# Zeros beside v written behind the first k transfers, and one transfer for both heads' rows of maxima

## What was changed

GpSimd's memset of all zeros in `v_all` goes from the start to behind `first_k_stack` and is split in four, one for two batches each, with a semaphore `s_zeros` of its own, on which the value matmuls wait at the first unit of every second batch.

The two parts of the maxima go to rows 31 and 63 of each head instead of 62 and 63. The four rows of a pair are then 32 partitions apart, and one DMA fills them where there were two (L490). The query scores still read rows 0 to 61 (`QUERY_ROWS`), and these now have row 31 among them, which must be zero then. In the first three uses of the buffers it is, by the filling; for the last two batches, which reuse buffer 0, SP issues one more DMA that writes zeros in rows 31 and 95, in 64 pieces of 128 elements, ahead of the mask rows and parts. The counts of the waits on `s_mr`, `s_const` and `s_stack` follow.

```diff
--- before.py
+++ after.py
@@ -40,7 +40,9 @@
 PITCH = 8
 HEAD_ROWS = D * PITCH
 ROW_MASK = 55
-ROW_MAX = 62
+ROW_MAX = 31
+MAX_PITCH = 32
+QUERY_ROWS = 62
 STACK_DMAS = 2 * SLOTS + BC
 FIRST_DMAS = SLOTS + 1
 STACKS = 3
@@ -248,6 +250,7 @@
         s_fill_k = [sem(f"s_fill_k{c}") for c in range(STACKS)]
         s_fill_q = [sem(f"s_fill_q{c}") for c in range(STACKS)]
         s_words = sem("s_words")
+        s_zeros = sem("s_zeros")
         s_sig = sem("s_sig")
         s_cond = sem("s_cond")
         s_small = sem("s_small")
@@ -357,6 +360,9 @@
                     c = PIECES[e][0] // BC
                     if c >= STACKS:
                         sp.wait_ge(s_b, 2 * BC * G * (c - STACKS + 1))
+                        sp.dma_start(q_stack[ROW_MAX:C:HEAD_ROWS, c % STACKS, :, :],
+                                     zero_row[:, :].unsqueeze(1).to_broadcast([1, 2 * G * CH // C, C]))\
+                          .then_inc(s_stack[e], 16)
                     else:
                         ones_rows(c)
                         sp.wait_ge(s_fill_k[c], 1)
@@ -421,7 +427,6 @@
             nc.gpsimd.memset(zero_row[:, :], 0.0).then_inc(s_const, 1)
             heads = v_all.rearrange("p b t h w -> p (b t h) w")
             nc.gpsimd.memset(heads[:, :, D:VW], 1.0).then_inc(s_const, 1)
-            nc.gpsimd.memset(heads[:, :, VW:V_WINDOW], 0.0).then_inc(s_const, 1)
 
 
             def second_part(e, i):
@@ -470,6 +475,9 @@
                 third_part(1, i)
             for j in range(1, 3):
                 first_k_stack(1, j)
+            for c in range(NC):
+                window = heads[:, c * BC * KT * H:(c + 1) * BC * KT * H, VW:V_WINDOW]
+                nc.gpsimd.memset(window, 0.0).then_inc(s_zeros, 1)
             for k in range(HALVES):
 
                 pool.wait_ge(s_ad, drained(item("scores", 4 * k + 3, 1)))
@@ -485,10 +493,8 @@
                 pool.wait_ge(*((s_ad, drained(item("turn", k))) if k < RING_TURNS else (s_turned, k - RING_TURNS + 1)))
                 c, at = divmod(k // 2, BC)
                 q0 = 4 * (k % 2)
-                for r in range(2):
-                    first = r * HEAD_ROWS + ROW_MAX
-                    pool.dma_start(q_stack[first:first + 2, c % STACKS, q0:q0 + 4, at * N:(at + 1) * N],
-                                   max_rows[G * r:G * (r + 1), k % 2, :]).then_inc(s_mr[k % 2], 16)
+                pool.dma_start(q_stack[ROW_MAX:C:MAX_PITCH, c % STACKS, q0:q0 + 4, at * N:(at + 1) * N],
+                               max_rows[:, k % 2, :]).then_inc(s_mr[k % 2], 16)
                 if k < 3:
                     later_parts(k + 2)
                 if k == 0:
@@ -609,7 +615,7 @@
                 c, at = b // BC, (b % BC) * N
                 if u % G == 0 and (b < BC or b % BC == 0):
                     e = piece_of(b)
-                    pe.wait_ge(s_stack[e], 16 * (FIRST_DMAS if b < BC else STACK_DMAS))
+                    pe.wait_ge(s_stack[e], 16 * (FIRST_DMAS if b < BC else STACK_DMAS + (c >= STACKS)))
                     if b < BC:
                         pe.wait_ge(s_first_k[b], 16 * SLOTS)
                     if b % BC == 0 and c < STACKS:
@@ -619,7 +625,7 @@
                 scores = [ring_bank(item("scores", u, r)) for r in range(2)]
                 for t in range(KT):
                     for r in range(2):
-                        rows = slice(r * HEAD_ROWS, r * HEAD_ROWS + ROW_MAX)
+                        rows = slice(r * HEAD_ROWS, r * HEAD_ROWS + QUERY_ROWS)
                         mm = nc.tensor.matmul(scores[r][:, t * N:(t + 1) * N],
                                               q_stack[rows, c % STACKS, g, at + t * 128:at + (t + 1) * 128],
                                               k_stack[rows, c % STACKS, g, at:at + N], start=True, stop=True,
@@ -676,7 +682,7 @@
                 v = 2 * u
                 if u % 4 == 0:
                     k = u // 4
-                    pe.wait_ge(s_mr[k % 2], 32 * (k // 2 + 1))
+                    pe.wait_ge(s_mr[k % 2], 16 * (k // 2 + 1))
                 if u == 0:
                     pe.wait_ge(s_inv, 2 * NP)
                 if u == 1:
@@ -700,7 +706,9 @@
                 if t == 0:
                     pe.wait_ge(s_e, 4 * q + 4)
                     if q == 0:
-                        pe.wait_ge(s_const, 10)
+                        pe.wait_ge(s_const, 9)
+                    if quad == 0 and b % BC == 0:
+                        pe.wait_ge(s_zeros, b // BC + 1)
                     if quad == 0 and b >= 1:
                         pe.wait_ge(s_turned, 2 * b + 1 - RING_TURNS + 1)
                 for j in range(4):
@@ -940,7 +948,7 @@
 
             def turned(k):
                 act.wait_ge(s_turn, k - RING_TURNS + 1)
-                act.wait_ge(s_mr[k % 2], 32 * (k // 2))
+                act.wait_ge(s_mr[k % 2], 16 * (k // 2))
                 nc.scalar.activation(max_rows[:, k % 2, :], bank[0:2 * G, turn_bank(k), 0:2 * 64].bitcast(BF16),
                                      ACT.Copy).then_inc(s_turned, 1)
 
@@ -978,7 +986,7 @@
 
             def shifted_whole(c):
                 if c == 0:
-                    act.wait_ge(s_stack[NP - 1], 16 * STACK_DMAS)
+                    act.wait_ge(s_stack[NP - 1], 16 * (STACK_DMAS + 1))
                 act.wait_ge(s_xn2, c + 1)
                 for i in range(BC):
                     b = BC * c + i
```

## What the kernel has to compute

```python
def _adaln(x, c, ...):
    sc = silu(c)
    shift = sc @ shift_w.T + shift_b
    scale = clip(sc @ scale_w.T + scale_b + 1.0, 0.1, 10.0)
    norm = maximum(linalg.norm(x, axis=-1) * 128 ** -0.5, EPS)
    return x / norm * norm_w * scale[:, None, :] + shift[:, None, :]

def _attention(x, mask, ...):
    q, k, v = heads of x @ qkv_w.T
    attn = q @ k.T * 8 ** -0.5          # masked keys get -inf
    return softmax(attn) @ v @ proj_w.T + proj_b

def _mlp(x, ...):
    x1, x2 = split(x @ w1.T + b1, 2)
    return silu(x1) * x2 @ w2.T + b2

x = x + _attention(_adaln(x, ...), mask)
x = x + _mlp(_adaln(x, ...))
```

## The kernel as it stood

| | us |
|---|---|
| median of three runs | 184.6 |
| the profiled execution | 184.62 |
| its span, first to last instruction | 182.8 |
| TensorE busy (matmuls) | 152.2 (83%) |
| VectorE busy | 142.0 (78%) |
| ScalarE busy | 134.2 (73%) |
| GpSimd busy | 86.2 (47%) |
| start, until the first query scores | about 22.7 |
| attention loop | about 22.7 to 140 |
| MLP and end | about 140 to 182.8 |

### One profiled run, no edit

One profiled execution on the slowest core, in us unless ns is written; L12 is line 12 of the kernel. 1 busy time (PEld: TensorE's weight loads), 2 busy tenths in 40 slices (PEclk: granted clock), 3 DMA queues, 4 the chain that ended last, 5 costly groups with the idle time before them and its releaser, 6 DMA issues.

```text
span 182.8 us, 3686 instructions
## 1 busy us (share of the span) xinstructions
PE 152.2 (83%) x1312; PEld 78.4 (43%) x1312; DVE 142.0 (78%) x234; ACT 134.2 (73%) x251; POOL 86.2 (47%) x134
## 2 busy tenths in 40 slices
PE   7277976687896999989889897989789985998992
PEld 7076523352333343423332332332224863785870
DVE  8955699564896999988699887897232956987993
ACT  7216986214786989897799976999976699699550
POOL 8901950981867133454463774217200443554750
PEclk9957999957999999999999999999999999999999
DMA  4920646244520227342103012012120300010103
GB/s 112 269 114 18 206 131 172 62 117 114 168 79 0 65 64 220 109 139 75 47 2 110 12 63 59 5 59 59 62 59 4 95 20 2 0 57 0 57 4 115
DMA packets 15336, 14.28 MB, mean 78 GB/s; under 512 B 2718, under 2 KB 14422, under 8 KB 15318
## 3 DMA queue, kind: packets, MB, share of 16 engines
q1 hardware_dynamic: 13910, 13.12, 24.0%
q0 software_dynamic: 1408, 0.93, 1.9%
HBM read 4.34 MB, written 3.15 MB: 41 GB/s over the span
## 4 chain that ended last, share of the span: by engine, by line
PE 41%; DVE 17%; ACT 14%; issue 14%; POOL 9%; DMA 3%; SPq 0%; DVEq 0%; ACTq 0%; POOLq 0%
ACT p_exp L995 10%; PE bank L708 9%; PE bank L623 6%; DVE neg_max L1146 6%; POOL gated_lo L526 5%; PE bank L689 4%; DVE sig L1064 3%; PE bank L595 2%; PE bank L558 2%; PE bank L570 2%; DMA o_den<-o_rows 2%; PE bank L581 2%; PE bank L663 2%; PE bank L654 2%; POOL q_stack L490 2%
## 5 line engine op out<-in xcount | busy, mean ns | idle before, releaser
L1146 DVE TENSOR_REDUCE neg_max<-bank 128x2 f32<-128x512 f32 x128 | 81.8, 687 | 10.2 <-PE bank L623 9.2
L995 ACT ACTIVATE p_exp<-bank 128x512 f32<-128x512 f32 x128 | 69.2, 594 | 9.6 <-PE bank L689 8.4
L708 PE MATMUL bank<-p_exp,v_all 128*25 128x256 f32 x512 | 40.3, 388 | 0.6
L623 PE MATMUL bank<-k_stack,q_stack 62*128 62x256 bf16 x256 | 25.6, 276 | 9.4 <-DVE neg_max L1146 7.3
L526 POOL TENSOR_TENSOR gated_lo<-rs,gated_hi 128x512 fp32r<-128x512 f32 x14 | 18.2, 1303 | 28.5 <-ACT gated_hi L1020 27.3
L490 POOL DMA_DIRECT2D q_stack<-max_rows x32 | 17.7, 556 | 29.1 <-ACT max_rows L944 22.9
L689 PE MATMUL bank<-q_stack,k_stack 64*128 64x256 bf16 x256 | 25.4, 273 | 4.0 <-ACT p_exp L995 3.8
L623 PEld LDWEIGHTS bank<-k_stack,q_stack 62*128 62x128 bf16 x256 | 8.4, 94 | 34.6 <-DVE neg_max L1146 28.6
L689 PEld LDWEIGHTS bank<-q_stack,k_stack 64*128 64x128 bf16 x256 | 11.2, 95 | 12.2 <-ACT p_exp L995 7.8
L708 PEld LDWEIGHTS bank<-p_exp,v_all 128*25 128x25 f32 x512 | 9.4, 102 | 15.7 <-ACT p_exp L995 8.0
L758 PE MATMUL bank<-h_hi,w_parts 128*128 128x512 f32 x32 | 13.0, 407 | 1.6 <-DVE rs L1270 1.4
(11 more groups left out here) (117 smaller groups left out, 229.2 us busy)
## 6 DMA issues: line engine op xcount, KB each, us to landing
q_stack<-parts SPq DMA_DIRECT2D x18, 128.0 KB
k_stack<-parts SPq DMA_DIRECT2D x18, 128.0 KB
o_rows<-o_sb SPq DMA_DIRECT2D x8, 256.0 KB, 2.1
o_num<-o_rows SPq DMA_DIRECT2D x8, 128.0 KB, 2.5
o_den<-o_rows SPq DMA_DIRECT2D x8, 128.0 KB, 3.3
out_t<-o_num SPq DMA_DIRECT2D x8, 128.0 KB, 1.9
back<-back_w SPq DMA_DIRECT2D x1, 832.0 KB, 7.8
x_sb<-x_t SPq DMA_DIRECT2D x3, 256.0 KB, 5.3
```

What stands on the lines that cost most here:

```text
L623: mm = nc.tensor.matmul(scores[r][:, t * N:(t + 1) * N], q_stack[rows, c % STACKS, g, at + t * 128:at + (t + 1) * 128], k_stack[rows, c % ...
L708: mm = nc.tensor.matmul(bank[32 * j:32 * j + V_WINDOW, 6 + b % 2, half * N:(half + 1) * N], v_all[:, b, t, :, :].rearrange("p h w -> p (h ...
L995: nc.scalar.activation(p_exp[:, u % 4, par, :, :], bank[:, RING + v % RING, :].rearrange("p (t q) -> p t q", t=KT), ACT.Exp, scale=D ** -0 ...
L1146: nc.vector.tensor_reduce(out=neg_max[:, k % 2, :, par, g], in_=bank[:, n % RING, :].rearrange("p (t k) -> p t k", t=KT), axis=AX.X, op=AL ...
```

## A guess before measuring

No single engine was taken to bound throughout; the chain passes between TensorE, VectorE and ScalarE, so gains lie at the start and where GpSimd is late. 184.6 - 3.6 - 1.5 - 1.65 + 0.15 = 178.0 us, range 174.5 to 181.5.

## Timing with the edit

Change in run time: -3.4%.

The changed kernel takes 177.68 us, the median of four runs (177.05 to 179.7), against 184.39 us before in the same set: a ratio of 0.966 with a 95% interval of 0.958 to 0.975. A median takes in every run of its set, while a ratio here compares means and leaves out runs more than 1.5% above the fastest of their kernel. The profiled execution took 177.62 us, with a span of 175.8 us, 7.0 less than before.

The account below looks back on a forecast made before the run.

Parts of the forecast that it names:

- The release of `sig`: At the start, `sig` no longer held beside GpSimd's 3.70 us memset, so TensorE's L535 starts earlier: 3.6 us gained.
- L423 would have to end first: Step at the start: `sig` ends at about 5.94, after GpSimd's last remaining memset ends at 5.91.
- The clock at the start: TensorE's matmuls L558 to L570 run at the higher clock after less idling: 1.5 us gained, bounds 0 and 2.0.
- The rival in which the clock stays low: At the start, TensorE's clock stays low as late as now, without the 1.5 us: 179.5 us, chance 0.17.
- The zeros at no cost: Four memsets behind the first k transfers, 3.70 to 4.7 us, fit GpSimd's idle 4.70 us: term 0.
- The lock on the norm: The moved memsets hold VectorE's `norm` (L1103): 0 to 2.0 us, taken as 0; as a rival 180.0 us, chance 0.08.
- The merged transfer: One transfer of maxima instead of two shortens three TensorE stalls by 0.55 us each: 1.65 gained, bounds 0 and 2.5.
- elsewhere the saving is worth nothing: Step for the merged transfers: outside the three stalls GpSimd waits for its input, so earlier issues gain nothing.
- The zeroing of row 31: One more DMA on SP's queue delays the output loads ScalarE waits for: +0.15 us, from 0 to 1.0.
- The second low stretch: Rival: TensorE's low clock around L595 at 37.95 goes too, say 2.5 us more gained: 175.5 us, chance 0.18.
- The late landing: Rival: merged transfers landing beyond 2.95 us stall TensorE's L689 at some 14 halves; 186.5 us at 3.55, chance 0.05.

Follow-up runs that it names:

- g3: Changed kernel with half of the zeros put back in one memset before GpSimd's first wait; profiled execution 183.91 us, one run.
- g4: Changed kernel with all zeros in one GpSimd memset started as soon as `cond` is done; profiled execution 183.57 us, one run.
- e4: e3 with the zeroing of row 31 issued after the last piece's transfers; median 177.75 us, ratio 0.964 to the kernel before.
- g1: The whole changed kernel run again unaltered, six times; median 178.99 us, ratio 0.975 to the kernel before.
- e3: Changed kernel with GpSimd's weight split in half 9 waiting until VectorE's norm is done; median 178.94 us, ratio 0.979 to the kernel before.
- e1: Kernel before with only the zeros moved, the two transfers of maxima kept; 180.2 us, ratio 0.986.
- g2: e1 run again unaltered, six times; median 179.32 us, ratio 0.979 to the kernel before.
- e2: Changed kernel with the zeros back in one memset at the start, so only the transfers are merged; 185.08 us, ratio 1.010 to the kernel before.
- f3: Changed kernel plus 18 filler matmuls on the constant where TensorE waits for VectorE; median 181.85 us, no ratio on record.
- f1: Kernel before plus 18 filler matmuls on the constant where TensorE waits for VectorE; median 185.8 us, ratio 1.014.

## Looking back

### Why the prediction was right, point by point

The forecast of 178.0 us was 0.3 above the first median, the range of 174.5 to 181.5 holds both medians, and the direction was right. The sum came out so because of its largest terms, and also because two effects that it left out, 1.27 less and 1.21 more, cancel. That they cancel is luck: the second is a cost that the prediction didn't see, and the first a rival that it had left out of the sum.

- *The release of `sig`, 3.6 us.* Right in cause, by g3 and g4, and short by 0.6: it measured 4.20. The step that failed is that L423 would have to end first (5.91 by the earlier trace rows). `sig` ends at 5.30, while L427 of the changed kernel is still running and L429 is still to come. The weights `front` were there by 5.2, as said: they landed 3.1 us after their issue again. The row of L541's load (5.86) names their DMA, but TensorE waits for `cond` ahead of that load (L540), and `cond` ends at 5.58 + 0.17 = 5.75; so some 0.6 us of room is left.
- *The clock at the start, 1.5 us.* The segment to the first maxima is 1.57 shorter in the profile. Over the profiles with the zeros moved it is 11.87 to 13.77 us, g4 aside, where `mask_sb` was held, so the term is 0 to 1.7 from profile to profile, as its bounds had said. The rival in which the clock stays low is what e4 (13.72) shows: its twelve matmuls on the constant take 2.77 us, as before. Its granted clock reads 1.00 all the same, from the start to 32 us, so in this stretch the durations tell the level and that column doesn't.
- *The zeros at no cost.* Right: 3.80 us in an idle time of which 1.25 is left, more than the "under 1" said, since the four memsets took the lower price.
- *The lock on the norm, 0 to 2.0, taken as 0.* Right: L1111 at 22.17 takes 0.68 us in the midst of the memsets of 19.06 to 22.86. Its one long run (1199 ns, where it was 1202) starts at 15.05, ahead of the zeros. By the Trainium skill, SBUF — State Buffer, section "Who interferes with whom", a VectorE instruction with two SBUF inputs is held by a GpSimd instruction that reads SBUF and not by one that only writes; this row, which the trace of before didn't have, agrees, and so does L1185, which was held beside L522 with its two inputs.
- *The merged transfer, 1.65.* The issues cost 0.58 us, 0.5 less than two, and the three waits shrank by 0.50, 0.60 and 0.60, as said; the segments show 0.12 (0.3 to 0.5 where both have the zeros moved, g1 and e3 against e1 and g2), 0.52 and 0.52. The step that failed is the sentence that elsewhere the saving is worth nothing: in half 9 GpSimd starts its split 0.5 us sooner behind the issue, on top of VectorE's norm, and that cost 1.2 us in three profiles (after, g1, g4) and 1.9 to 2.0 in three more in which the clock fell behind it (e2, g3, f3). Before, the norm ended just as the split began. So the net of this term, put at 1.65, is about nothing. The prediction asked what the moved memset would hold, and not what an earlier GpSimd would.
- *The zeroing of row 31, +0.15.* Not borne out: ScalarE's wait is longer by 0.4 us, but e4 and e1 have the same wait.
- *The second low stretch, a rival of 2.5.* Partly so: 1.27 in the profile, and anything from 18.5 to 23.5 us between the profiles. The clock goes with the spread of the times: in g1 the three runs with a mean granted clock of 0.99 took 177.5 to 178.6 us, and the three at 0.95 to 0.97 took 179.4 to 180.9. In which stretch it fell is known for the profiled run alone, so it isn't shown that this stretch is what moves the medians.
- *The late landing.* It didn't come: the source view of L496 has `DMA to landing us min/median/max: 1.7/2.2/2.9`, under the 2.95 us from which it would have cost anything, if only just at its maximum.

### What to carry to other kernels

A short VectorE instruction that takes microseconds while GpSimd writes or reads SBUF may be held and not slow; two ends that agree are the sign, and changing the length of GpSimd's work is the test. Moving GpSimd's work pays if the new place has no VectorE instruction of a kind that it holds; that GpSimd is idle there is not enough (g4). Saving time on an engine off the path also shifts everything behind it, so look at what each shifted instruction will then lie beside. Where the clock moves by itself, compare segments of the profile and not only medians.

### What the runs showed of the hardware that was not expected

- A single-input VectorE instruction from SBUF to SBUF was held although its row starts before the memset's: L1079 in g4 starts at 5.66, the memset at 5.87, and VectorE goes on at 9.70. The norm at L1185 starts 0.14 us before L522 and is held too. But GpSimd was not idle at either start: in g4 a smaller memset (L429, 5.39 to 5.94) ran into the large one, and ahead of L522 it was issuing a transfer (L496, 85.68 to 86.26). So by the rows alone starting before the holder's own row doesn't save an instruction; whether starting ahead of all of GpSimd's work would is not tested.
- Without the large memset `sig` got through at 5.30, 0.02 us behind the end of one of GpSimd's smaller memsets (`ones_row`, 4.76 + 0.52 = 5.28) and with two more to come. Its 0.84 us are still long beside the 0.15 of `gain` at L1094, of the same shape, so it may have been held a little there too (not tested). With the large memset it was held from 4.46 on, in all four profiles that have the whole or the half of it there (before, e2, f1, g3), although the memset's row begins at 5.8. Why isn't settled.
- The clock fell to 1.2 GHz for a few microseconds in stretches that differ from run to run, also in the attention loop and the MLP, and fillers in one place moved the low stretch to another.
